# Two-layer sandwich kernel: router choices moved by one expert, two ScalarE copies and one GpSimd power moved up their queues

**Profiler page.** The page is one execution under the profiler, slowest core; times in us unless marked ns, Lnnn a source line. Parts: engine busy times, 40 slices in busy tenths (PEclk is TensorE's granted clock), DMA queues, the critical chain, the costliest instruction groups (busy, mean ns, idle before and its releaser), DMA issues. The chain is left out here.

```text
span 732.8 us, 18073 instructions
## 1 busy us (share of the span) xinstructions
PE 638.3 (87%) x6992; PEld 566.8 (77%) x6992; DVE 509.6 (70%) x1360; ACT 353.5 (48%) x817; POOL 326.8 (45%) x328
## 2 busy tenths in 40 slices
PE   4998999999999999999999999999995795535994
PEld 3897898899788978897989788978894783424773
DVE  6577476287658765877577667766775779956886
ACT  3532434562646374647454645465454245432441
POOL 3144001260377047614771566157516726632763
PEclk9999899999999999999999999999999797865998
DMA  8400000341045004401350124023501503301000
GB/s 304 141 16 17 2 1 16 89 102 30 15 119 114 18 26 109 121 12 26 108 130 1 47 88 131 2 47 89 131 2 47 215 1 87 144 1 59 0 30 29
DMA packets 35129, 48.86 MB, mean 67 GB/s; under 512 B 3810, under 2 KB 16740, under 8 KB 34660
## 3 DMA queue, kind: packets, MB, share of 16 engines
q1 hardware_dynamic: 35044, 47.71, 23.1%
HBM read 42.20 MB, written 1.31 MB: 59 GB/s over the span
## 5 line engine op out<-in xcount | busy, mean ns | idle before, releaser
L1353 ACT ACTIVATE arena<-bank 128x512 f32<-128x512 f32 x222 | 123.3, 594 | 92.3 <-PE bank L907 43.4
L1468 ACT ACTIVATE arena<-bank 128x256 f32<-128x256 f32 x160 | 61.5, 384 | 127.9 <-PE bank L1138 127.9
L1136 PE MATMUL bank<-arena_r,weights_r 128*128 128x256 f32 x320 | 98.7, 309 | 11.3 <-DVE arena L1855 9.9
L1887 DVE TENSOR_TENSOR arena<-bank,mask 128x512 f32<-128x512 f32 x128 | 79.7, 682 | 24.7 <-PE bank L930 19.9
L1855 DVE TENSOR_TENSOR arena<-bank,arena 128x256 f32<-128x256 f32 x160 | 66.6, 423 | 39.0 <-ACT arena L1468 38.0
L1138 PE MATMUL bank<-arena_r,weights_r 128*128 128x256 f32 x320 | 91.6, 286 | 0.0
L1137 PE MATMUL bank<-arena_r,weights_r 128*128 128x256 f32 x320 | 91.6, 286 | 0.0
L1071 PE MATMUL bank<-w2T,arena 128*128 128x128 f32 x640 | 86.0, 278 | 0.2
L1071 PEld LDWEIGHTS bank<-w2T,arena 128*128 128x128 f32 x640 | 79.1, 193 | 1.2 <-DVE arena L1855 0.9
L1693 DVE TENSOR_TENSOR_SCAN hs<-bank,state,drive 128x256 f32<-128x256 f32 x96 | 66.5, 734 | 10.1 <-ACT bank L1297 7.8
L1136 PEld LDWEIGHTS bank<-arena_r,weights_r 128*128 128x128 f32 x320 | 62.3, 195 | 14.4 <-DVE arena L1855 12.6
(11 more groups left out here) (214 smaller groups left out, 1406.6 us busy)
## 6 DMA issues: line engine op xcount, KB each, us to landing
bc_ring<-bc_rows SPq DMA_DIRECT2D x48, 512.0 KB, 4.9
arena<-bc_rows SPq DMA_DIRECT2D x16, 512.0 KB, 10.0
arena<-arena SPq DMA_DIRECT2D x32, 128.0 KB, 5.1
x<-x_dram SPq DMA_DIRECT2D x4, 256.0 KB, 7.3
weights<-w1T_dram SPq DMA_DIRECT2D x1, 1024.0 KB, 5.6
weights<-w3T_dram SPq DMA_DIRECT2D x1, 1024.0 KB, 7.8
w2T<-w2T_dram SPq DMA_DIRECT2D x1, 1024.0 KB, 10.1
arena<-W_dram SPq DMA_DIRECT2D x4, 256.0 KB, 2.8
```

The source lines that it names most:

```text
L1136: pe.matmul(ab, w_hi[:, e, part_m], xg_hi, start=True, stop=False)
L1353: act.activation(dst, bank[bank_of(job)][:], ACT.Copy).then_inc(drained[bank_of(job)], 1)
L1468: act.activation(sil[:, m, :], bank[2 * m][:, 0:G], ACT.Silu).then_inc(sil_ready, 1)
L1887: dve.tensor_tensor(dst, bank[bank_of(job)][:], mask[:], ALU.mult)\
```

**Timings so far.**

- median of 3 runs: 733.27 us (732.72 to 736.45)
- profiled execution: 734.63 us, span 732.8 us
- TensorE busy: 638.3 us (87%)
- VectorE busy: 509.6 us (70%)
- ScalarE busy: 353.5 us (48%)
- GpSimd busy: 326.8 us (45%)

**Task.**

```python
x = L0_attn_x                                                    # (1, 2048, 128)
x = x + layernorm(L0_attn(layernorm(x)))                         # 16 heads of 64, causal, three running states
x = x + layernorm(L0_ffn(layernorm(x)))                          # 8 routed experts (top 2) and 2 shared, hidden 256
x = x + layernorm(L1_attn(layernorm(x)))                         # selective scan, 16 states, then x 128x128
x = x + layernorm(L1_ffn(layernorm(x)))                          # 2 of 8 experts picked by the mean token, gelu

# L0_ffn router
logits = xf @ router_w.T + expert_bias
rw, sel = top_k(logits, 2); rw = softmax(rw)
combine = einsum('tk,tke->te', rw, one_hot(sel, 8))
out = sum over e of combine[:, e] * (silu(xf @ w1[e].T) * (xf @ w3[e].T)) @ w2[e].T

# L1_attn scan
delta = softplus(x @ W_delta); B_sel = x @ W_B; C_sel = x @ W_C; A = -exp(A_log)
h = h * exp(delta_t * A) + (delta_t * x_t) * B_t;  y_t = h . C_t
```

**Modification.** Five orders change and no arithmetic does. In GpSimd's queue of slot 16 the power of row 14's second variance runs after the first scan step in place of the second, and both powers of row 15 run ahead of the last sum of that slot. In ScalarE's queue of a slot the two normed scan rows run ahead of the keys' copies, and the copy of B and C ahead of the decay of the second step. In VectorE's queue of a group of experts the logits are read beside expert 0, the first choice is taken beside expert 1 in place of 0, the second beside expert 2, and the weights beside expert 3. In the code, the index i of these experts runs from 0.

```diff
--- before.py
+++ after.py
@@ -744,8 +744,15 @@
                 for i, j in enumerate(steps):
                     if (j + 1) % NH and j + 1 < EARLY:
                         drive_step(j + 1)
+                    if s == NT and i == 1:
+
+                        weighted(j)
+                        row_rstd(NT - 1)
+                        next_row_rstd(NT - 1)
+                        y_add(j - 1)
+                        continue
                     scan_step(j)
-                    if i == 1:
+                    if i == (0 if s == NT else 1):
                         next_row_rstd(t)
                     if i == min(2, len(steps) - 1) and s < NT - 1:
                         tile_lower(s + 1)
@@ -763,8 +770,6 @@
                 if s in EXPERTS_AFTER:
                     gate_power(EXPERTS_AFTER[s])
                     tail_powers(EXPERTS_AFTER[s])
-            row_rstd(NT - 1)
-            next_row_rstd(NT - 1)
             delta_x(LATE)
             for j in STEPS[NT + 1]:
                 if j + 1 < EARLY:
@@ -1381,10 +1386,10 @@
                     return
                 copy("q0", q_T[odd][:, 0:W])
                 copy("q1", q_T[odd][:, W:2 * W])
+                if prepared is not None:
+                    group_normed(prepared)
                 copy("k0", k_tok[:, 0:W])
                 copy("k1", k_tok[:, W:2 * W])
-                if prepared is not None:
-                    group_normed(prepared)
                 if not first:
                     copy("wt0", w_tok[:, 0:W])
                     copy("wt1", w_tok[:, W:2 * W])
@@ -1393,9 +1398,9 @@
                 behind(0)
                 copy("v0", v_tok[odd][:, 0:W])
                 copy("v1", v_tok[odd][:, W:2 * W])
-                behind(1)
                 if prepared is not None:
                     bc_copy(prepared)
+                behind(1)
                 if s < NT - 1:
                     tile_upper(s + 1)
                 copy("kt0", k_T[:, 0:W])
@@ -1759,12 +1764,15 @@
             def wide(v):
                 return v.unsqueeze(2).to_broadcast([P, GT, E0])
 
+            def route_logits(g):
+
+                dve.wait_ge(logit_filled, g + 1)
+                route.mark(dve.tensor_tensor(logit[:], bank[MISC][:, 0:GT * E0].rearrange("p (t e) -> p t e", t=GT),
+                                             bias[:], ALU.add))
+
             def route_choice(g, c):
 
-                if c == 0:
-                    dve.wait_ge(logit_filled, g + 1)
-                    step(dve.tensor_tensor(logit[:], bank[MISC][:, 0:GT * E0].rearrange("p (t e) -> p t e", t=GT),
-                                           bias[:], ALU.add))
+                route.wait()
                 step(dve.tensor_reduce(top[:, c, :], logit[:], AX.X, ALU.max))
                 step(dve.tensor_tensor(hit[:], logit[:], wide(top[:, c, :]), ALU.is_equal))
                 step(dve.tensor_tensor(hit[:], hit[:], rank[:], ALU.mult))
@@ -1854,9 +1862,11 @@
                             dve.wait_ge(ye_filled, NE * g + i - 1)
                         dve.tensor_tensor(hid[:, i % 2, m, :], bank[2 * m + 1][:, 0:G], sil[:, m, :], ALU.mult)\
                            .then_inc(hid_ready, 1)
-                    if i < 2:
-                        route_choice(g, i)
-                    elif i == 2:
+                    if i == 0:
+                        route_logits(g)
+                    elif i < 3:
+                        route_choice(g, i - 1)
+                    elif i == 3:
                         route_weights(g)
                     if i >= 2:
                         add_result(g, i - 2)
```

**Forecast.** TensorE was taken to bound the kernel up to about 560 us, the last row's chain near 565. ScalarE 2.8, router 2.5 and last rows 1.4 sum to 6.7 us; 5.3 kept after frictions gave 728.0 us, range 724.5 to 731.5.

**Outcome.** Run time went down by 0.51%.

Twenty executions of each kernel, taken in turn, gave a median of 730.63 us after the change (725.25 to 736.11) and 734.68 us before (732.19 to 737.62). The ratio is 0.9949, with a 95% interval of 0.9928 to 0.9970: about 0.5% faster, 3.7 us of 734.7 (the medians alone differ by 4.05). The profiled execution after the change took 729.11 us, span 727.3 us.

What follows compares the result with a forecast made beforehand.

Steps and rivals of the forecast that it cites:

- the router's term: Experts of groups 1 to 6: spreading the router cuts TensorE's 7.1 us of waits for the hidden product; 2.5 us kept.
- the reserve about ScalarE's: Slots with scan steps: little stays of 1.3 us each, as the scores need banks freed by copies behind GpSimd's chain.
- Group 7 was forecast to give nothing: Experts of the last group: the longest wait, 2.8 us, comes from weights that stay beside GpSimd's work, so no gain.
- ScalarE's term: Six slots: earlier normed scan rows and B and C copy save 0.3 us in five, 1.3 in one; 2.8 us.
- the one slot without scan steps: The attention slot without scan steps: it keeps the whole 1.3 us of removed TensorE waits.
- a risk of the experts: Third expert: crowding stalls TensorE 1.5 us more in five groups and lowers its clock, for 737 us; slower 0.05.
- GpSimd's term: Last rows: row 15's power is ready about 2 us earlier, softplus then limits, transposes move up some 1.4 us.

**Why the prediction was right.**

The forecast was 728.0 us (5.3 below the 733.27 then known), in a range of 724.5 to 731.5, with a chance of 0.67 for faster. The kernel became 0.51% faster by the ratio, 730.63 against 734.68 us; that is 0.9 us inside the upper end of the range. TensorE was the bound engine from 100 to 550 us as the forecast had it (47.3 to 49.0 us busy of each 50; 38.8 and 45.2 in the first two). The mechanism of the router's term and the reserve about ScalarE's held. That the sum came near is in part luck, since the misses of its terms cancel (below).

**Main cause.** The gain is in the main the router's. With the router's order alone the kernel took 729.49 us against 734.40 (ratio 0.9934, 0.9913 to 0.9955); with ScalarE's moves alone 734.44 (0.9996), with GpSimd's powers alone 733.64 (0.9989). Before the change, VectorE made the first choice between the products of expert 0 and those of expert 1, and TensorE stood 1.0 to 1.3 us in each of groups 1 to 6 until the delayed product came. Taken one expert later the choice delays nothing, and those groups' experts became 0.3 to 1.5 us shorter each.

**The router's term: right mechanism, too small.** Of the 7.1 us that TensorE waited in groups 1 to 6 the forecast kept 2.5: one or two whole waits in the first groups and 0.2 us in each of groups 2 to 6, since the weights would meet the scan output's statistics beside expert 3. Measured, groups 0 to 6 gave 4.0 us: group 1 1.54, groups 2 to 6 0.30 to 0.65 each (2.35), group 0 only 0.1. The returned wait is real and stands where it was forecast, one expert later, but it is 0.68 us and not 1.0. With the scan output's statistics moved one expert on in the changed kernel, these five groups gave another 0.73 to 0.82 us each, which shows that the meeting at expert 3 was what held them.

**Group 7 was forecast to give nothing,** since its wait of 2.8 us comes from the weights, which stay beside GpSimd's work. It gave 1.4 us (34.21 to 32.80). With the weights one expert later the wait was 1.8 us, not 2.8, and with the router's order alone the group took 32.47. But with GpSimd's powers alone it took 32.87, its wait unchanged at 2.85. What differed was the granted clock, 0.50 in the group's first products: in the four profiled kernels with the earlier powers it was back at 1.00 between 4.1 and 5.3 us into the group, in the three without them between 6.9 and 7.1. So both edits shorten this group. Their gains do not add up in the changed kernel, and their shares in it are not shown.

**Why the choice had been so long** was not in the forecast. In groups 1 to 6 two operations of 128x16 took 0.42 to 0.77 and 1.2 us, against 0.17 us each in groups 0 and 7. Both have two operands in SBUF, and each lasted until GpSimd's 1.3 us operation beside it ended (454.15 and 454.12 us in group 5). After the change the two together took 0.34 to 0.77 us. In group 0, where they were short at the old place too and the granted clock was 1.00, TensorE did not wait for the next product, and the change gave 0.1 us: the wait goes with the long choice, and not with the place alone. No run moved the choice clear of GpSimd and left it beside expert 0, so the two are not told apart by an experiment. The Trainium skill, "SBUF — State Buffer", section "SBUF: two separate sides", says that a VectorE operation with two SBUF inputs and a GpSimd operation that reads SBUF take turns on one port pair, each for its whole length. By that rule, the trace agrees: in groups 1 to 6 the stretched operations end within 0.04 us of GpSimd's.

**ScalarE's term: 2.8 us forecast, no gain that the total shows (0.9996, 0.9969 to 1.0023, with the two moves alone).** The forecast took each slot's waits, 1.39 us in the five slots with scan steps, to come back almost whole, and that was right; the 0.3 us that it kept in each was still too much. The normed rows and the B and C copy did come earlier, and two waits of 0.58 and 0.81 us went. But the second half of the keys' scores needs two banks that ScalarE's copies of the attention output free, and those copies stood behind the row bias and the softplus. In slot 14, 1.32 of the 1.39 us came back as a wait there. From the end of one group's experts to the start of the next, two slots, the kernel took 40.4 or 41.5 us from slot 6 on, whether the two moves were in or not (and 43.03 where the clock fell, below). This is shown by a run: with the softplus put behind the two copies the changed kernel took 722.23 us in place of 730.63, and its pairs of slots 39.2 to 40.3.

For the one slot without scan steps, slot 4, the forecast kept 1.3 us. Here it read the profile wrong: it spread the 5.0 us of waits for B and C evenly over seven places, but they are five of 0.81 us in slots 6, 8, 10, 12 and 14 and two of 0.46 later, and slot 4 had only the wait of 0.58. That pair of slots became 0.8 us shorter in the changed kernel and 1.2 with the two moves alone. It varies by itself: 40.13 to 40.26 us in the three profiled kernels without the two moves, 38.78 to 39.73 in the four with them.

**What took some of it back.** Short waits were joined to a long one. In slot 8 of the changed kernel TensorE stood 2.38 us at the scores, after which the granted clock fell to 0.50 for some 3 us, the lower of its two levels (1.2 of 2.4 GHz); the pair of slots took 43.03 us in place of 41.45. In the three profiled kernels without the two ScalarE moves the longest wait at this place in slots 6 to 14 was 0.73 us, and the clock did not fall there. The forecast had named the clock only as a risk of the experts.

**GpSimd's term: 1.4 us forecast** for the last rows of slot 16, which come to TensorE's transposes for group 7. The transposes' wait fell from 3.68 to 2.76 us, and the stage from 20.13 to 19.21, 0.9 us; with this edit alone it was 18.96, 1.2 less. The chain went as forecast up to row 15's bias (its power began 1.97 us earlier in the stage, 2 were forecast), which took 1.21 us in place of 0.16, since GpSimd's sum, now right behind the power, ran beside it. So the bias, not softplus (which ended at 561.56), let the last rows go at 562.09.

**The sum.** 6.7 us less 1.4 for frictions was forecast. The stages of the two profiled executions give 6.7 us up to the result of group 7, and the rest took 1.2 longer. So 6.7 us stands against 6.7 by luck: the router's groups 0 to 6 gave 1.5 more than forecast and group 7 gave 1.4 that was forecast as nothing, while the slots gave 0.4 in place of 2.8 and the last rows 0.9 in place of 1.4. The 1.2 us that the rest took is near the 1.4 kept for frictions. Its cause is open: this last part took 129.9 to 131.3 us in seven profiled executions of seven kernels, none of which changed it, and the clock falls at different places of it.

**What to carry to other kernels.**

A short operation between two products is priced by what it delays and by who runs beside it: here two operations of 0.17 us took 1.8 beside GpSimd, and TensorE waited 1.0 to 1.3 us for what stood behind them. A wait that goes is a gain only if the next resource on that queue comes earlier too, so follow the bank's release to the copy that frees it, and move what stands ahead of that copy. Measure the edits of a change one by one: the two moves that removed 7.5 us of visible waits on the bound engine took the kernel from 734.40 to 734.44 us.

**What the runs showed of the hardware that was not expected.**

One small VectorE operation beside GpSimd goes with the length of a pair of slots. The row bias (128x1) takes 0.16 us, or 1.2 us when GpSimd's drive starts just ahead of it. Before the change this came in slots 6, 8 and 12, and after it in slots 8 and 12; the pairs were 40.4 us without it and 41.5 with it (43.03 where the clock fell). The other profiled kernels agree, pair by pair (39.2 to 39.6 and 40.3 with the softplus moved), though no run moved this operation alone. In slot 8 after the change:

```profile
272.79 1.27 POOL L669 TENSOR_TENSOR drive<-dx,bc_ring 128x512 f32<-128x512 f32 x1
272.86 1.21 DVE L1674 SCALAR_TENSOR_TENSOR c_bias<-c_mv,c_rstd 128x1 f32<-128x1 f32 x1 [1.53 <-POOL c_rstd L638]
```

Equal waits do not always cost equal clock. In five slots of three kernels TensorE stood still for 2.37 or 2.38 us at the scores; in three of them the granted clock fell right after it and the pair took 43.03 us, in two it stayed at 1.00 and the pair took 41.44 and 41.46. None of the waits of 1.3 us at the same place was followed by a fall. The changed kernel by stretches, slot 8 and then slot 12: TensorE busy us, granted clock, DMA share, GB/s:

```profile
276.80:280.30 3.50, 3.46 (x25) 0.59 0.98 218
421.80:425.30 3.50, 3.45 (x38) 1.00 0.65 205
```

Single executions of one kernel spread by 5 to 11 us here (725.25 to 736.11 after the change), while a stage between fixed points often repeats to 0.1 us across kernels (group 3's experts took 30.80, 30.77 and 30.79 us in the changed kernel, with the router's order alone and with the softplus moved). A change of 0.5% in this kernel is read from stages sooner than from totals.
